# Half of each head's key tiles turned by VectorE in 32x32 squares and four transfers a head

**Profiler page.** How to read it: one execution, slowest core, us unless ns; L and a number is a source line. 1 busy time by engine, 2 the same in 40 slices (tenths; PEclk the granted TensorE clock), 3 DMA queues, 4 the chain that set the end, 5 groups by cost and what they waited for, 6 DMA issues and landing times.

```text
span 1955.7 us, 29661 instructions
## 1 busy us (share of the span) xinstructions
PE 1943.1 (99%) x9863; PEld 1633.1 (84%) x9863; DVE 1475.4 (75%) x3136; ACT 1147.9 (59%) x2461; POOL 727.5 (37%) x858
## 2 busy tenths in 40 slices
PE   9999999999999999999999999999999999999998
PEld 8888888788888888888888888888888888788887
DVE  6766666787777777777777777777777788867887
ACT  5445554676666666666766666666666667732221
POOL 2222342233343433332433333233333343527763
PEclk9999999999999999999999999999999999999999
DMA  5777778863545636354553726355352537321221
GB/s 216 287 282 287 290 280 317 278 223 107 184 167 184 194 108 205 97 184 152 181 170 91 235 74 215 108 161 168 119 186 73 195 121 214 128 87 46 85 87 65
DMA packets 112086, 334.87 MB, mean 171 GB/s; under 512 B 9152, under 2 KB 9152, under 8 KB 107200
## 3 DMA queue, kind: packets, MB, share of 16 engines
q1 hardware_dynamic: 111792, 332.72, 51.0%
q10 hardware_dynamic: 144, 0.26, 0.0%
HBM read 211.31 MB, written 88.08 MB: 153 GB/s over the span
## 4 chain that ended last, share of the span: by engine, by line
PE 95%; DVE 2%; ACT 2%; issue 1%; POOL 0%; ACTq 0%; DVEq 0%; POOLq 0%
PE a_proj L1334 17%; PE a_turned L1334 17%; PE a_score L1347 11%; PE a_av L1371 11%; PE a_proj L48 9%; PE a_proj L1358 5%; PE a_turned L1358 5%; PE a_proj L1762 4%; PE a_av L1762 4%; PE a_score L48 3%; PE a_av L48 3%; ACT c_prob L1042 1%; PE a_score L1737 1%; PE a_turned L1721 1%; PE a_turned L623 1%
## 5 line engine op out<-in xcount | busy, mean ns | idle before, releaser
L981 POOL TENSOR_SCALAR c_prob<-c_prob,all_rden 128x512 f32<-128x512 f32 x512 | 348.6, 693 | 883.5 <-DVE all_rden L1151 883.5
L1042 ACT ACTIVATE c_prob<-a_score,all_negmax 128x512 f32<-128x512 f32 x512 | 347.6, 684 | 212.0 <-DVE all_negmax L1145 209.2
L1145 DVE TENSOR_REDUCE all_negmax<-a_score 128x1 f32<-128x512 f32 x512 | 329.4, 685 | 186.8 <-PE a_score L1347 186.4
L1347 PE MATMUL a_score<-c_ks,c_qs 128*128 128x512 f32 x1024 | 277.6, 391 | 3.2 <-ACT c_prob L1042 2.9
L1371 PE MATMUL a_av<-c_pt,c_vs 128*128 128x512 f32 x1024 | 277.1, 391 | 0.0
L1347 PEld LDWEIGHTS a_score<-c_ks,c_qs 128*128 128x128 f32 x1024 | 190.5, 188 | 44.7 <-ACT c_prob L1042 5.9
L1371 PEld LDWEIGHTS a_av<-c_pt,c_vs 128*128 128x128 f32 x1024 | 192.0, 188 | 39.8
L1191 DVE TENSOR_TENSOR c_pt<-a_proj,c_pt 128x512 fp32r<-128x512 f32 x258 | 171.9, 686 | 26.9 <-ACT c_pt L1070 24.9
L1334 PE MATMUL a_proj<-all_second_buffer,c_wq 128*128 128x512 f32 x756 | 188.0, 397 | 0.0
L1334 PE MATMUL a_turned<-all_third_buffer,all_first_buffer 128*128 128x512 f32 x732 | 182.6, 398 | 0.0
L1191 DVE TENSOR_TENSOR c_pt<-a_turned,c_pt 128x512 fp32r<-128x512 f32 x254 | 169.0, 686 | 9.0 <-ACT c_pt L1070 5.3
(11 more groups left out here) (215 smaller groups left out, 3278.0 us busy)
## 6 DMA issues: line engine op xcount, KB each, us to landing
all_first_buffer<-ctxT_scratch SPq DMA_DIRECT2D x64, 512.0 KB, 7.7
c_wk<-wk_scratch SPq DMA_DIRECT2D x64, 512.0 KB, 3.9
c_wq<-wq_scratch SPq DMA_DIRECT2D x64, 512.0 KB, 6.0
all_second_buffer<-x1T_scratch SPq DMA_DIRECT2D x16, 2048.0 KB, 14.7
c_ks<-c_ks SPq DMA_DIRECT2D x128, 256.0 KB, 6.9
ctxT_scratch<-s_csp SPq DMA_DIRECT2D x8, 2048.0 KB, 7.4
c_y<-y_steps_scratch SPq DMA_DIRECT2D x16, 1024.0 KB, 6.3
y_steps_scratch<-c_y SPq DMA_DIRECT2D x15, 1024.0 KB, 10.2
```

The source lines that it names most:

```text
L981: nc.gpsimd.tensor_scalar(prob[:, n % 2, i, :], prob[:, n % 2, i, :], rden[:, n % 2, i:i + 1], 1.0, ALU.mult, ALU.mult).then_inc(p_ready, 1)
L1042: nc.scalar.activation(prob[:, n % 2, i, :], spsum[:, i % 2, :], ACT.Exp, bias=negmax[:, n % 2, i:i + 1], scale=1.0, accum_out=den[:, n % ...
L1145: nc.vector.tensor_reduce(negmax[:, n % 2, i:i + 1], spsum[:, i % 2, :], AX.X, ALU.max, negate=True).then_inc(smax, 1)
L1347: ins = nc.tensor.matmul(spsum[:, i % 2, :], qs[:, j % 2, e, i * P:(i + 1) * P], ks[:, j % 2, e, m, :], start=(m == HI), stop=(m == LO))
```

**Timings so far.**

| | before |
|---|---|
| median of 3 runs | 1958.29 us (1957.91 to 1958.37) |
| the profiled execution's own time | 1957.6 us |
| its span in the profile | 1955.7 us |
| PE busy | 1943.1 us, 99% |
| DVE busy | 1475.4 us, 75% |
| ACT busy | 1147.9 us, 59% |
| POOL busy | 727.5 us, 37% |
| share of the chain that ended last | PE 95%, DVE 2%, ACT 2%, issue 1% |
| DMA moved | 334.87 MB, mean 171 GB/s |
| granted PE clock | 1.00 in nearly every stretch |

**Computes.**

```python
x = _layernorm(x + _L0_attn_ref(x, W))
q = (x @ Wq + bq)      # 8 batches, 16 heads, 512 queries, 64
k = (ctx @ Wk + bk)
v = (ctx @ Wv + bv)
att = softmax(einsum('bhqd,bhkd->bhqk', q / sqrt(8), k))
out = einsum('bhqk,bhkd->bhqd', att, v)
x = _layernorm(x + out.reshape(8, 512, 1024) @ Wo + bo)
x = _layernorm(x + _L0_ffn_ref(x, ...))
```

**Modification.** Of the four key tiles of a head, PE still turns two (TURNED). The other two (FLIPPED, key columns 256 to 511) are turned by DVE, one instruction for each of the head's four query tiles, in 32x32 squares; every fourth key goes to the same square, so that a square lands on 32 partitions. Four transfers a head (SP's queue) send the squares from SBUF to SBUF, each from 32 partitions to all 128. When they have landed, ACT copies the high part from SBUF, and POOL subtracts it in place for the low part; both were copies or subtractions from PSUM before (ACT and DVE). The first two heads and the last are still turned by PE as a whole. The queries lie in another order in these products, and the step that takes a head's output from PSUM puts them back by a strided pattern. The products with the values come later by some tiles; the list of projections in a step is rearranged; loads of context, x1 and the value and output weights move from SP's queue to ACT's, in pieces spread over the steps; some buffers move.

```diff
+    Q, FLIPPED = 32, 2
+    TURNED = T - FLIPPED
+    SQUARES = P // Q
...
-    MIDDLE = ["V3", "K2", "Q2", "O0", "O1", "O2", "K3", "Q3", "O3"] + NEXT
+    MIDDLE = ["Q1", "K2", "Q2", "V3", "O0", "O1", "K3", "Q3", "O2", "O3"] + NEXT
...
+    WHOLE = (0, 1, HH * GROUPS - 1)
+    FLIPS = {head: n + 1 for n, head in enumerate(h for h in range(HH * GROUPS) if h not in WHOLE)}
...
+    def turned_in(g, step):
+        n, half = divmod(step, 2)
+        return [(g, T * n + k) for k in ((2 * half, 2 * half + 1) if HH * g + n in WHOLE else (half,))]
+
+    def valued_in(g, step):
+        n, half = divmod(step, 2)
+        tiles = [(n - 1, 1)] if half else [(n - 2, 2), (n - 2, 3), (n - 1, 0)]
+        return [x for x in (tile_of(g, *tile) for tile in tiles) if x]
...
+    def landed_head(g, step):
+        n = step // 2 - 1
+        return None if step % 2 == 0 or HH * g + n not in FLIPS else (g, n) if n >= 0 else (g - 1, HH - 1)
...
+    def send_squares(g, n):
+        head = HH * g + n
+        sp.wait_ge(flipped, T * FLIPS[head])
+        wait(sp, av_mm, T * (head - 1))
+        for a in range(SQUARES):
+            sp.dma_start(as_f32(landing[:, head % 2, a, :, :]).rearrange("p k n -> p (k n)"),
+                         squares_out[head % 2][a * Q:(a + 1) * Q].rearrange("p m k i q -> p (m k i q)")).then_inc(
+                             landed[head % 2], 16)
...
+        if head and step % 2 == 0:      # in sync_step, for the head that is step // 2
+            send_squares(*head)
...
+    def flip_lo_tile(g, n, k):
+        head = HH * g + n
+        pool.wait_ge(flip_hi, FLIPPED * (FLIPS[head] - 1) + k + 1)
+        whole = landing[:, head % 2, :, k, :]
+        nc.gpsimd.tensor_tensor(whole, as_f32(whole), by_square(as_f32(flip_hi_part[:, k, :])),
+                                ALU.subtract).then_inc(flip_lo, 1)
...
+    BULK = {3: [("v", (0, 1))], 4: [("v", (2, 3))], 10: [("o", (0, 1))], 11: [("o", (2, 3))], 6: [("c", 0), ("c", 1)], 7: [("c", 2), ("c", 3)], 8: [("x", 0), ("x", 1)], 9: [("x", 2), ("x", 3)]}
...
+    def flip_hi_tile(g, n, k):
+        head = HH * g + n
+        act.wait_ge(landed[head % 2], 16 * SQUARES * LANDINGS[head])
+        wait(act, av_mm, T * (head - 1) + TURNED + k + 1)
+        nc.scalar.copy(by_square(flip_hi_part[:, k, :]), as_f32(landing[:, head % 2, :, k, :])).then_inc(flip_hi, 1)
...
+            if landed_head(g, step):        # first in each odd step of ACT; POOL's list has flip_lo_tile first
+                for k in range(FLIPPED):
+                    flip_hi_tile(*landed_head(g, step), k)
...
+    def flip(g, t):
+        n, i = divmod(t, T)
+        head = HH * g + n
+        dve.wait_ge(p_ready, TILES * g + t + 1)
+        if i == 0:
+            wait(dve, landed[head % 2], 16 * SQUARES * (LANDINGS[head] - 1))
+        nc.vector.transpose(squares_out[head % 2][:, :, :, i, :].rearrange("p m k q -> p k m q"),
+                            prob[:, n % 2, i, TURNED * P:].rearrange("p (k j m) -> p k m j", k=FLIPPED, m=SQUARES)).then_inc(
+                                flipped, 1)
...
+            for tile in turned_in(g, step):
+                pt_lo_tile(*tile)
+            for tile in ahead(g, step - 1):     # last in each step of DVE
+                if HH * tile[0] + tile[1] // T in FLIPS:
+                    flip(*tile)
```

More of the change, by code:

```diff
@@ L157, in add_bo, with load_piece, load_half @@
         nc.gpsimd.tensor_tensor(x2[:, i, :], x2[:, i, :], held.bo[:, :], ALU.add).then_inc(held.norm2.summed, 1)
[L160 to L173, removed]
+def load_piece(eng, dst, parts, order, k, loaded):
+    n = dst.shape[-1]
+    eng.dma_start(as_f32(dst[:, :, k, :]),
+                  parts.rearrange(f"p ({order} n) -> p k a n", a=2, n=n)[:, k]).then_inc(loaded, 16)
+def load_half(eng, dst, parts, h, loaded, pieces=range(4)):
+    for k in pieces:
+        eng.dma_start(as_f32(dst[:, :, k, :]),
+                      parts[h * dst.shape[2] + k].rearrange("p (a n) -> p a n", a=2)).then_inc(loaded, 16)
 def self_attention(nc, sc, held, banks, x, xT, ctxT, wqT, wkT, wv, wpair, biases, ident, x1, xparts, cparts, wparts,
@@ L283, in sync_next_stage @@
         sp.wait_ge(c_stored, 16 * (NB - 1))
-        load_ctx(nc, held, cparts, 0)
+        for k in range(K):
+            load_piece(sp, held.first, cparts[0], "k a", k, held.c_loaded[k])
         sp.wait_ge(s_mm, T * NB)
         sp.wait_ge(w_stored, 16 * NWP * (NB - 1))
-        load_half(nc, held.third, wparts[2], 0, held.wv_loaded)
+        load_half(sp, held.third, wparts[2], 0, held.wv_loaded)
         sp.wait_ge(x_lo, K * NB)
@@ L771, in cross_attention @@
     SCHEDULE = [[item_of(g, name) for name in
-                 (FIRST + NEXT_TO_FIRST if g == 0 else LAST if g == GROUPS - 1 else MIDDLE)] for g in range(GROUPS)]
+                 (FIRST if g == 0 else LAST if g == GROUPS - 1 else MIDDLE)] for g in range(GROUPS)]
     EPILOGUE = [("O", GROUPS - 1, j) for j in range(T)]
@@ L794, in ahead, with tile_of @@
         return [] if g + h == GROUPS else [(g + h, t), (g + h, t + 1)]
-    def hole(g, step):
-        return step >= 0 and SCHEDULE[g][step] is None
+    def tile_of(g, head, k):
+        return (g, T * head + k) if head >= 0 else (g - 1, T * (head + HH) + k) if g else None
+    WHOLE = (0, 1, HH * GROUPS - 1)
+    FLIPS = {head: n + 1 for n, head in enumerate(h for h in range(HH * GROUPS) if h not in WHOLE)}
+    LANDINGS = {head: sum(h % 2 == head % 2 for h in FLIPS if h <= head) for head in FLIPS}
+    def turned_in(g, step):
[5 more added lines that the diff above has]
+        return [x for x in (tile_of(g, *tile) for tile in tiles) if x]
     users = list(PROLOGUE)
@@ L803, in cross_attention @@
         for step, item in enumerate(steps):
-            users += ([item] if item else []) + [("T", g, 2 * step), ("T", g, 2 * step + 1)]
+            users += ([item] if item else []) + [("T", *tile) for tile in turned_in(g, step)]
             if g == GROUPS - 1 and step >= STEPS - 2:
@@ L847, in bank_of, with squares @@
         return (tpsum if BANK[user] < 2 else projp)[:, BANK[user] % 2, :]
+    def squares(bank):
+        return bank.rearrange("p (a i q) -> p i a q", a=SQUARES, i=T)
     def op_of(g):
@@ L908, in sync_first, with sync_step @@
         before.sync_end()
[L910 to L914, removed]
+    def sync_step(g, step):
+        item, last = SCHEDULE[g][step], g == GROUPS - 1
+        head = (g, step // 2) if HH * g + step // 2 in FLIPS else None
+        if step == 4 and g in WEIGHT_GROUPS:
             me.after.sync_raw(WEIGHT_GROUPS.index(g))
[L916 to L942, removed]
@@ new lines, in sync_step @@
+        if item and item[0] in "KQV":
+            letter, G, j = item
+            sp.wait_ge(proj_mm, made(*item))
+            if letter == "V" and j == 3 and G % NB == NB - 1:
+                if last:
+                    me.after.sync_expert()
+            n = PAIRS * G + j + 1
+            if letter in "KQ" and n < PAIRS * GROUPS:
+                pair = n // (PAIRS * NB) * PAIRS + n % PAIRS
+                if letter == "K":
+                    load_pair(wk, wkparts, pair, wk_loaded)
+                else:
+                    load_pair(wq, wqparts, pair, wq_loaded)
+            if letter == "Q" and j == 3 and last:
+                me.after.sync_bias()
+                me.after.sync_shared()
@@ L943, in sync_group @@
+        if head and step % 2 == 0:
+            send_squares(*head)
+        if item and item[0] == "K":
+            double_k(item[1], item[2])
+        if item == ("O", g - 1, T - 1):
             store_y(g - 1)
+        if g and step == (STEPS - 1 if last else 13):
+            sp.wait_ge(y_stored, 16 * g)
             load_y(g)
[L945 to L954, removed]
@@ L955, in sync_group @@
-        if g in WEIGHT_GROUPS:
-            me.after.sync_split(WEIGHT_GROUPS.index(g))
-        if g in (GROUPS - 3, GROUPS - 2):
+        if g == 0 and step == 9:
+            sync_second()
+        if g in WEIGHT_GROUPS and 9 <= step < 9 + K:
+            me.after.sync_split(WEIGHT_GROUPS.index(g), step - 9)
+        if step == 5 and g in (GROUPS - 3, GROUPS - 2):
             me.after.sync_first(g - GROUPS + 3)
-        if opens:
-            sp.wait_ge(wo_loaded, 16 * K * (h + 1))
-        sp.sem_inc(wo_ready, 1)
@@ L963, in sync_all @@
     def sync_all():
         sync_first()
-        for h in range(HALVES):
-            for b in range(NB):
-                sync_group(NB * h + b, b, h, b == 0, b == NB - 1)
+        for g in range(GROUPS):
+            for step in range(STEPS):
+                sync_step(g, step)
         for i in range(T):
@@ L1019, in pool_group @@
                 add_bo(nc, held, g - GROUPS + 2, 0, [step])
-            if g == GROUPS - 1 and step in (4, 6, 8, 12):
-                if step == 4:
+            if g == GROUPS - 1 and step in (9, 11, 13, 14):
+                if step == 9:
                     pool.wait_ge(av_mm, TILES * g)
```

(134 more changed lines are left out.)

185 lines of the change are left out of this document (101 added, 84 removed).

**Estimate beforehand.** The prediction took PE to bound the stage: 1958 us, less 140 us for 1000 block transposes, plus 25 us for stalls and waits, gives 1843 us, with 1815 to 1900 us in 8 cases of 10.

**Outcome.** Change in run time: -3.1%.

The kernel with the change takes 1897.95 us (median of 4 runs, 1894.01 to 1898.82) against 1958.15 us before (median of 4 runs too, 1957.91 to 1958.37): a ratio of 0.9689, 95% interval 0.9672 to 0.9705, some 60 us less. The profiled execution took 1897.92 us, its span is 1896.0 us.

A forecast was written before the change was run, and what follows sets the result against it.

The forecast's parts named there:

- 140 us off the path by 0.14 us a block: In the cross-attention stage, 1000 block transposes leave PE at 0.14 us each, taking 140 us off the path.
- The same gain in all 256 steps: In the cross-attention stage, a two-tile step falls from 5.44 to 4.88 us if nothing else binds.
- 25 us for stalls: Allowance of 25 us for late landings of squares and for cross-engine waits that the shorter step uncovers.
- A flip for 0.4 us, DVE at 87% and not binding: On DVE, a 256-column flip takes 0.4 us; DVE rises from 77% to some 87% of a step, not binding.
- Landing in time, mostly, and late in the steps with bulk loads: Squares land 7 to 10 us after issue, against about 9.8 us available; late in steps with bulk loads.
- The way to a slower time: Squares landing after 11.5 us stop ACT and the exponentials at every head: about 2037 us; slower was given 0.11.

**Why the direction was right and the size was not.**

The change makes the kernel 60 us faster (1958.15 to 1897.95 us), and the main cause is the one forecast: TensorE (PE), which sets the pace in the middle of the cross-attention, turns 1000 of the 128x128 blocks fewer. With 756 such blocks left out of the kernel before, and nothing put in their place, the time fell by 76.2 us. With the change's new order and moved loads but no head turned by VectorE (DVE), it was 1981 us, 24 us above before, of which 17 us were a wait of that run's own. So the gain is from the blocks; none was seen to come from the moved loads or the new order.

The forecast was 1843 us with a range of 1815 to 1900 us: the time lies inside it, but only 2 us below its upper end and 55 us above the likeliest case. The 55 us add up. Of the 140 us that the forecast took off, 30 were never there (the price of a block), 39 were lost at the two ends of the stage and 11 in its middle; the forecast had allowed 25 us for losses. Below, "the 13 groups" are the second to the fourteenth of the 16, in which every step has a projection.

- **140 us off the path by 0.14 us a block: mis-sized.** The figure was the blocks' busy time divided by their count, and what stands with the time and profile before, that this quotient is what one block adds, does not hold. Four blocks in a row are busy for 0.60 us, but the next work's weights load 0.55 us after the first block's, and with eight blocks 0.99 us after: 0.11 us a block. The starts of two blocks lie 109 ns apart in the median, and with 756 blocks left out the 13 groups lost 0.110 us a block. 1000 blocks are 110 us, 30 us less than forecast. For 128x128 in bf16 within one kernel, the Trainium skill, TensorE: Matmul & The Clock Gate, Part 4: PE-mode transpose, gives about 275 ns. The trace agrees as to the duration (272 ns, in float32), and that duration is not what a block costs PE here.
- **The same gain in all 256 steps: the step that failed most.** The sum took the pace of 600 to 1000 us for the whole stage. In the 13 groups the time fell by 80.0 us, of some 91 us that their 832 blocks are worth at 0.110 us. In the first group and the last two, where the other 168 blocks should have given 18.5 us, it rose by 20.1 us: 39 us of the shortfall. In the first and the last, some steps have no projection, and in the 15th DVE has the next norm's work as well, so PE's shorter steps turned into waits: its idle time grew from 1.6 to 12.3 us in the first group, from 0 to 4.0 us in the 15th and from 2.8 to 14.0 us in the 16th with what follows. Even with 756 blocks left out and no other load added, the first group won only 1.9 us and the last with what follows 1.5 us.
- **25 us for stalls: too little, and mostly in another place.** Of the 39 us lost at the ends, DVE's flips (each turns the 256 columns of one query tile) are the largest part that was shown: with the flips of the last two groups and of most of the first left out, the last two groups and what follows were 12.5 us shorter, up to 3.4 us of it by PE's clock, and the whole kernel took 1888.16 us (its runs spread by 10 us). The flips stand last in DVE's list of a step, just ahead of the next step's maxima, so the exponential and then the next scores come later; PE's waits for the exponential grew from 2.9 to 19.1 us, all at the ends.
- **A flip for 0.4 us, DVE at 87% and not binding: mis-sized, and right for the middle alone.** A flip of 256 columns takes 0.615 us, and DVE is at 90% in the middle. It still does not bind there: PE is busy for 399 of 400 us, and with half of each flip left out the 13 groups got no shorter. In the last two groups, which the sum did not look at, DVE's list sets the step: in the 15th it is busy for 80 of 89 us, and with its flips left out that group took 83.1 us. For 128x128 in bf16, the Trainium skill, VectorE: DVE Perf Modes, The three transpose paths, gives 311 ns. The run with half of each flip had 383 ns for 128x128 in float32, somewhat above it.
- **Landing in time, mostly, and late in the steps with bulk loads: right.** From the first of a head's four issues to the last landing the median is 4.6 us, sooner than the 7 to 10 us forecast. In 34 of 125 heads it is 7.1 to 10.6 us, and 30 of these are the fourth and the fifth head of a group, beside the loads of context and x1. ScalarE (ACT) waits 40 us for the squares in all, but with three of four transfers left out the kernel took 1890.72 us, only 7.2 us less, of which 5.8 us lie in the 13 groups: about half of the 11 us lost there. The way to a slower time, by squares that land after 11.5 us at every head, did not come about.
- **Open.** The first group lost 8.3 us although it has one projection less. With the second head flipped too it takes 79.7 us in place of 82.9, in part because 8 more blocks leave PE and its clock falls once in place of twice. What the flips and the transfers cost there is not told apart from the clock: with most of its flips left out it took 83.6 us, with three of four transfers left out 82.5 us, but PE's clock was at half for 13.7 and 10.2 us in these runs, against 6.8 us in the change. In the change PE also waits 2.5 us there for a weight piece, while the transfer engines are full; with three of four transfers left out that wait is gone, but one of 2.5 us for an x1 piece stands in its place. In the 16th group and what follows, 308.2 us without flips against 304.6 us before, the later products with the values and the extra projection are likely parts, and not separated.

**What to carry to other kernels.**

Price an instruction that leaves a pipelined engine by the distance between two starts, or by leaving it out, and not by busy time over count: here that was 0.110 us in place of 0.140. When work moves from the engine that binds to others, sum by stage. Where another engine is close behind the binding one (here the first and the last groups, with steps that have no projection, and the 15th with the norm's work on DVE), the binding engine's gain turned into waits, and the stage paid for what the other engines were given. There, look at which engine's list runs without idle time around the wait.

**What the runs showed of the hardware.**

The granted PE clock was 1.00 throughout the stage before. After, it fell to half (1.2 GHz of 2.4) for 3.4 us four times in the stage, twice in the first group and once in each of the last two, each time at or soon after the end of a wait of PE of 2.5 to 3.1 us; the first came after waits of 2.1 and 3.1 us at the third head. Windows of the kernel after:

```profile
382.00:386.00 4.00, 3.12 (x14) 2.22 (x14) 1.99 (x6) 1.83 (x6) 1.36 (x2) 1.00 0.02 8
386.00:390.00 4.00, 1.51 (x4) 1.18 (x5) 2.85 (x8) 2.34 (x6) 1.17 (x2) 0.80 0.00 0
388.50:391.50 3.00, 3.00 (x8) 2.27 (x9) 2.06 (x5) 1.64 (x4) 1.36 (x2) 0.50 0.00 0
```

At most half of each dip is lost, 1.7 us, so by this estimate up to 7 us in all: such waits of PE can cost more than their length.

A flip's time is not in proportion to its columns, nor cheap by column: 383 ns for 128 and 615 ns for 256 are 1.8 ns for each further column with 0.15 us besides (an estimate from these two forms, which also differ in their strides), while DVE's 512-column pass took 0.69 us in all.

Four transfers of 128 KB, each from 32 partitions to 128, had landed 4.6 us after the first was issued in the median head, but 7.1 to 10.6 us after it in 34 of 125 heads, 30 of them heads at whose turn context and x1 pieces were loaded.
